# Encoder block: query and value scaling on ScalarE and their bias on GpSimd, key part on VectorE, first scores in four banks, weight turns moved

**Profiler page.** How to read it: one execution, slowest core, us unless ns; L and a number is a source line. 1 busy time by engine, 2 the same in 40 slices (tenths; PEclk the granted TensorE clock), 3 DMA queues, 4 the chain that set the end, 5 groups by cost and what they waited for, 6 DMA issues and landing times.

```text
span 208.5 us, 3896 instructions; the slowest of 8 cores (207.1 to 208.5 us)
## 1 busy us (share of the span) xinstructions
PE 196.6 (94%) x1296; PEld 148.8 (71%) x1301; DVE 167.6 (80%) x460; ACT 147.5 (71%) x280; POOL 72.5 (35%) x95
## 2 busy tenths in 40 slices
PE   7899998999999999999999999999999898897993
PEld 2367857888788888888888878888876655675542
DVE  2689998768899888899888899989965556786572
ACT  3557738976789879999879789879736275446540
POOL 3244894499830166620166565000001111000300
PEclk9999999999999999999999999999999999999999
DMA  3999994200000000000067000000031000000000
GB/s 58 286 266 97 232 334 172 82 2 0 0 3 0 2 0 3 0 2 0 0 185 243 2 2 0 3 2 0 0 95 21 0 5 0 3 0 3 0 0 6
DMA packets 7234, 10.99 MB, mean 53 GB/s; under 512 B 784, under 2 KB 4656, under 8 KB 7088
## 3 DMA queue, kind: packets, MB, share of 16 engines
q1 hardware_dynamic: 6928, 10.64, 19.1%
q10 hardware_dynamic: 288, 0.11, 0.2%
HBM read 10.72 MB, written 0.03 MB: 52 GB/s over the span
## 4 chain that ended last, share of the span: by engine, by line
PE 79%; DVE 10%; DMA 3%; issue 3%; ACT 2%; POOL 1%; SPq 0%; POOLq 0%; DVEq 0%; ACTq 0%
PE ps_s L547 28%; PE ps_o L547 23%; PE mx L547 21%; PE setup L547 4%; DMA xf<-in_ctx 3%; DVE stats L1422 1%; DVE junk L1489 1%; POOL rstd L1821 1%; DVE mv L1428 1%; ACT L1229 1%; DVE Ql L1482 1%; DVE xf L1436 1%; POOL lrs L1915 1%; ACT arena L1325 0%; DVE lst L1584 0%
## 5 line engine op out<-in xcount | busy, mean ns | idle before, releaser
L1204 ACT ACTIVATE prob<-ps_s,maskb 128x512 f32<-128x512 f32 x68 | 46.9, 690 | 6.4 <-PE ps_s L547 5.3
L1210 ACT CAST probh<-prob 128x512 fp32r<-128x512 f32 x68 | 42.2, 620 | 10.1 <-PE ps_o L547 8.2
L1489 DVE CUSTOM_DVE_ANT_0 junk<-mx,maskrow 128x512 bf16<-128x512 f32 x64 | 41.5, 688 | 4.5 <-PE mx L547 4.4
L470 POOL TENSOR_TENSOR probl<-prob,probh 128x512 fp32r<-128x512 f32 x25 | 32.4, 1299 | 21.3 <-ACT probh L1210 21.3
L470 DVE TENSOR_TENSOR probl<-prob,probh 128x512 fp32r<-128x512 f32 x42 | 31.4, 752 | 2.2 <-ACT probh L1210 1.9
L547 PE MATMUL ps_s<-Ql,xTh 128*128 128x512 f32 x68 | 27.3, 402 | 0.0
L547 PE MATMUL mx<-xTh,Qh 128*128 128x512 f32 (+1 forms) x80 | 26.5, 391 | 0.6 <-DVE mxs L1489 0.2
L547 PE MATMUL ps_s<-Qh,xTl 128*128 128x512 f32 x68 | 26.8, 395 | 0.0
L547 PE MATMUL ps_s<-Qh,xTh 128*128 128x512 f32 x68 | 26.8, 394 | 0.0
L547 PE MATMUL ps_o<-probl,xh 128*128 128x512 f32 x63 | 25.5, 405 | 0.0
L547 PE MATMUL ps_o<-probh,xl 128*128 128x512 f32 x63 | 24.7, 393 | 0.0
(11 more groups left out here) (384 smaller groups left out, 363.4 us busy)
## 6 DMA issues: line engine op xcount, KB each, us to landing
w2q<-in_w SPq DMA_DIRECT2D x1, 1152.0 KB, 15.0
xf<-in_ctx SPq DMA_DIRECT2D x2, 512.0 KB, 7.9
xf<-in_ctxT SPq DMA_DIRECT2D x1, 1024.0 KB, 6.0
wkT<-in_ctx SPq DMA_DIRECT2D x1, 1024.0 KB, 8.0
wsq<-in_squares SPq DMA_DIRECT2D x1, 652.0 KB, 9.4
prob<-in_swiglu_out SPq DMA_DIRECT2D x1, 576.0 KB, 5.3
arena<-in_Wkv SPq DMA_DIRECT2D x1, 512.0 KB, 9.9
arena<-in_Wout SPq DMA_DIRECT2D x1, 512.0 KB, 11.3
```

The source lines that it names most:

```text
L470: eng.tensor_tensor(probl[:, n % 3, :], prob[:, n % 3, :], probh[:, n % 3, :].bitcast(F32), ALU.subtract).then_inc(s_pl[low_engine(n)], 1)
L1204: act.activation(prob[:, n % 3, :], ps_s[n % 2][:, :], ACT.Exp, bias=maskb[:, i:i + 1]).then_inc(s_exp, 1)
L1210: act.copy(probh[:, n % 3, :], prob[:, n % 3, :]).then_inc(s_ph, 1)
L1489: mx_done(dve.tensor_tensor_reduce(junk[:, MX_NUMBER[step] % MXB, :], mx[:, :], maskrow[:, 512 * c:512 * c + 512], 1.0, -3.0e38, ALU.add, ...
```

**Old kernel.**

- time, median of 3 runs (lowest to highest): 210.6 us (210.53 to 210.77)
- profiled execution: its own time: 210.25 us
- its span, slowest core (all cores): 208.5 us (207.1 to 208.5)
- busy: PE, DVE, ACT, POOL: 196.6, 167.6, 147.5, 72.5 us
- granted TensorE clock over the encoder's 176 to 198 us: 1.00

**Computes.**

```python
q = x @ Wq.T + bq
k = x @ Wk.T + bk
v = x @ Wv.T + bv
# qm, km, vm: reshaped to (batch * 16, 128, 8), without moving heads apart
att = softmax(einsum('nqd,nkd->nqk', qm, km))
att_out = einsum('nqk,nkd->nqd', att + batch_pos, vm)
att_out = att_out.reshape(b, 128, 128) @ Wo.T + bo
att_block = layer_normalize(att_out + x)
ff = (att_block @ W1.T + b1) @ W2.T + b2
return layer_normalize(ff + att_block)      # x here is itself normalised first
```

**Modification.** ScalarE multiplies the query and the value product by lrs into `padded`, GpSimd adds their bias in place, and VectorE does scale and bias of the keys alone. Key, query and value products each have a bank of their own. The first four score groups have a bank and a maximum of their own (e_s0 to e_s3), the other four stay two to a bank (e_s4, e_s5). Turn 7 comes after the scores instead of before, turns 8 and 9 after e_o, and turns 10 to 14 all after e_ff with one `keep_warm` each. The normalised row, the centred row and a small sum move to other places in VectorE's order; the transposes of e_v follow those of e_p1. Semaphore declarations are left out of the diff.

```diff
@@ -176,7 +176,7 @@
 TAIL_FILLS = (list(ATTENTION_BANK)
               + ["f_hT", "f_log", "f_h0", "f_h1", "f_h2", "f_t0", "f_t1", "f_t2", "f_t3", "f_t4", "f_y"]
               + ["x_hT", "x_s0", "x_s1", "x_p0", "x_p1", "x_p2", "x_o0", "x_o1"]
-              + ["e_hT", "e_qk", "e_value", "e_s0", "e_s1", "e_s2", "e_s3", "e_p0", "e_v", "e_p1", "e_p2", "e_o", "e_oT", "e_zT", "e_wo", "e_ff"]
+              + ["e_hT", "e_key", "e_query", "e_value"] + [f"e_s{i}" for i in range(6)] + ["e_p0", "e_p1", "e_v", "e_p2", "e_o", "e_oT", "e_zT", "e_wo", "e_ff"]
               + ["g_hT", "g_log", "g_h0", "g_h2", "g_h1", "g_t0", "g_t1", "g_t2", "g_t3", "g_t4", "g_y"])
 TAIL_NUMBER = {name: n for n, name in enumerate(TAIL_FILLS)}
 LN_A, LN_F, LN_C, LN_E, LN_Z, LN_Z2, LN_G = range(7)
...
@@ -388,18 +388,23 @@
         c_neg = sem("negated_identity_ready")
         x_all, x_weight = sem("x_smallest_negmax"), sem("x_quarter_weights")
         e_pad = sem("e_padding_zeroed")
-        e_in, e_k, e_q, e_vt = sem("e_padded"), sem("e_keys_turned"), sem("e_queries_turned"), sem("e_values_turned")
+        e_k, e_q, e_vt = sem("e_keys_turned"), sem("e_queries_turned"), sem("e_values_turned")
+        e_scaled, e_biased = sem("e_queries_and_values_scaled"), sem("e_queries_and_values_biased")
         e_res = sem("e_residual_ready")
         e_normal = sem("e_normalised")
         e_max, e_att, e_out = sem("e_negmax"), sem("e_probabilities"), sem("e_token_order")
         g_max, g_tanh, g_silu, g_u, g_shared = sem("g_half_negmax"), sem("g_tanh"), sem("g_silu"), sem("g_silu_gated"), sem("g_shared_silu_scaled")
         x_done = sem("x_finished")
 
-        freed = {"a_o": (a_out, 1), "f_log": (f_exp, 1), "g_log": (g_tanh, 1), "g_h2": (g_silu, 3), "g_h0": (g_silu, 2), "g_h1": (g_silu, 5)}
+        freed = {"a_o": (a_out, 1), "f_log": (f_exp, 1), "g_log": (g_tanh, 1), "g_h2": (g_silu, 3), "g_h0": (g_silu, 2), "g_h1": (g_silu, 5),
+                 "e_query": (e_scaled, 1), "e_value": (e_scaled, 2)}
         for i in range(4):
             freed.update({f"a_s{i}": (a_soft, i + 1), "a_q": (a_mask, 1), "a_k": (a_keys, 1)})
-            freed.update({f"e_s{i}": (e_att, i + 1)})
+
             freed.update({f"f_h{i}": (f_u, min(2 * i + 2, FU)), f"x_s{i}": (x_exp, i + 1)})
+
+        for i in range(6):
+            freed[f"e_s{i}"] = (e_att, i + 1)
 
         def tile(k, i):
             return KT * k + (i + 1) % KT + 1
...
@@ -997,26 +1002,27 @@
             centred_turn("e_hT", "x_o1", P)
             keep_warm(1)
             pe.wait_ge(read["e_hT"], 1)
-            full(mm(start("e_qk")[0:R, 0:2 * P], hT[:, 0:R], wT[:, 4:6, :].rearrange("p s c -> p (s c)")))
-            full(mm(start("e_value")[0:R, 0:P], hT[:, 0:R], wT[:, 6, :]))
+            for name, s in (("e_key", 5), ("e_query", 4), ("e_value", 6)):
+                full(mm(start(name)[0:R, 0:P], hT[:, 0:R], wT[:, s, :]))
             turn(6, 7)
-            keep_warm(2)
+            keep_warm(1, 256)
+            pe.wait_ge(e_k, 1)
+            pe.wait_ge(e_q, 1)
+
+            def scores_of(i, g, n, tl):
+
+                rows, positions = slice(32 * g, 32 * g + 32), slice(P * (2 * i + n), P * (2 * i + n) + P)
+                return mm(tl, W1[rows, positions], W1[rows, 512 + positions.start:512 + positions.stop])
+
+            for n in range(2):
+                for g in range(RG):
+                    full(scores_of(0, g, n, start(f"e_s{2 * n + g}")[:, 0:P]))
+            for g in range(RG):
+                tl = start(f"e_s{4 + g}")
+                scores_of(1, g, 0, tl[:, 0:P])
+                full(scores_of(1, g, 1, tl[:, P:2 * P]))
             turn(7, 8)
             keep_warm(1)
-            pe.wait_ge(e_q, 1)
-            pe.wait_ge(e_k, 1)
-            for half_of_heads in range(2):
-                for g in range(RG):
-                    start(f"e_s{2 * half_of_heads + g}")
-                for n in range(2):
-                    n4 = 2 * half_of_heads + n
-                    for g in range(RG):
-                        rows, positions = slice(32 * g, 32 * g + 32), slice(P * n4, P * n4 + P)
-                        last = mm(bank(f"e_s{2 * half_of_heads + g}")[:, P * n:P * n + P], W1[rows, positions],
-                                  W1[rows, 512 + P * n4:512 + P * n4 + P])
-                        if n == 1:
-                            full(last)
-            turn(8, 10)
 
             def probabilities_turned(name, first, end):
                 tl = start(name)
...
@@ -1024,16 +1030,16 @@
                     last = pe.transpose(tl[:, P * (j - first):P * (j - first) + P], W0[:, P * j:P * j + P], ident)
                 full(last)
 
-            pe.wait_ge(e_att, 2)
+            pe.wait_ge(e_att, 4)
             probabilities_turned("e_p0", 0, 4)
+            pe.wait_ge(e_att, 5)
+            probabilities_turned("e_p1", 4, 6)
             pe.wait_ge(e_vt, 2)
             tl = start("e_v")
             for n4 in range(4):
                 last = pe.transpose(tl[:, R * n4:R * n4 + R], W1[0:R, 1024 + P * n4:1024 + P * n4 + P], ident[0:R, 0:R])
             full(last)
-            pe.wait_ge(e_att, 3)
-            probabilities_turned("e_p1", 4, 6)
-            pe.wait_ge(e_att, 4)
+            pe.wait_ge(e_att, 6)
             probabilities_turned("e_p2", 6, 8)
             tl = start("e_o")
             pe.wait_ge(read["e_v"], 1)
...
@@ -1049,7 +1055,7 @@
                     for g in range(RG):
                         last = mm(tl[R + 32 * g:R + 32 * g + 32, P * n4:P * n4 + P], vk[:, n4, 32 * g:32 * g + 32], relB[:, 4 * g + n4, :])
             full(last)
-            turn(10, 12)
+            turn(8, 10)
             keep_warm(1)
             pe.wait_ge(e_out, 1)
             full(pe.transpose(start("e_oT")[:, 0:R], o128[0:R, :], ident[0:R, 0:R]))
...
@@ -1065,12 +1071,9 @@
             full(mm(start("e_ff")[0:R, 0:P], hT[:, 0:R], wT[:, 8, :]))
 
 
-            turn(12, 13)
-            keep_warm(4)
-            turn(13, 14)
-            keep_warm(4)
-            turn(14, 15)
-            keep_warm(2)
+            for n in range(10, 15):
+                turn(n, n + 1)
+                keep_warm(1)
             pe.wait_ge(h_ready, 1)
             full(pe.transpose(start("g_hT")[:, 0:R], h[0:R, :], ident[0:R, 0:R]))
             keep_warm(2)
...
@@ -1332,24 +1335,37 @@
             act.copy(W1[:, 512:1024], tl[:, :]).then_inc(read["x_p2"], 1)
 
 
-            turn(5, 8)
-            for i in range(2):
+            turn(5, 6)
+            act.wait_ge(ln_rstd, LN_E + 1)
+            act.wait_ge(e_pad, 1)
+            for name, s in (("e_query", 0), ("e_value", 2)):
+                act.mul(padded[:, 16 * s:16 * s + 16, 0:8], filled(act, name)[0:R, 0:P].rearrange("p (c j) -> p c j", j=8),
+                        lrs[0:R, 0:1]).then_inc(e_scaled, 1)
+            turn(6, 7)
+
+            def exp_scores(i, g, n, scores):
+
+                n4, c = 2 * i + n, 4 * i + 2 * g + n
+                return act.activation(W0[:, P * c:P * c + P].rearrange("p (t c) -> p t c", c=HA),
+                                      scores.rearrange("p (c t) -> p t c", c=HA), ACT.Exp,
+                                      bias=s16[:, 0, 4 * g + n4:4 * g + n4 + 1])
+
+            for n in range(2):
                 for g in range(RG):
-                    act.wait_ge(e_max, 2 * i + g + 1)
-                    tl = filled(act, f"e_s{2 * i + g}")
-                    for n in range(2):
-                        n4, c = 2 * i + n, 4 * i + 2 * g + n
-                        ins = act.activation(W0[:, P * c:P * c + P].rearrange("p (t c) -> p t c", c=HA),
-                                             tl[:, P * n:P * n + P].rearrange("p (c t) -> p t c", c=HA), ACT.Exp,
-                                             bias=s16[:, 0, 4 * g + n4:4 * g + n4 + 1])
-                    ins.then_inc(e_att, 1)
+                    act.wait_ge(e_max, 2 * n + g + 1)
+                    exp_scores(0, g, n, filled(act, f"e_s{2 * n + g}")[:, 0:P]).then_inc(e_att, 1)
+            for g in range(RG):
+                act.wait_ge(e_max, 5 + g)
+                tl = filled(act, f"e_s{4 + g}")
+                exp_scores(1, g, 0, tl[:, 0:P])
+                exp_scores(1, g, 1, tl[:, P:2 * P]).then_inc(e_att, 1)
+            act.copy(W2[:, 1536:1792], filled(act, "e_p1")[:, 0:256]).then_inc(read["e_p1"], 1)
             act.copy(vk[:, :, :].rearrange("p n c -> p (n c)"), filled(act, "e_v")[:, 0:4 * R]).then_inc(read["e_v"], 1)
-            act.copy(W2[:, 1536:1792], filled(act, "e_p1")[:, 0:256]).then_inc(read["e_p1"], 1)
-
-            turn(8, 12)
+
+            turn(7, 10)
             act.copy(hT[:, 0:R], filled(act, "e_zT")[:, 0:R]).then_inc(read["e_zT"], 1)
             silu_set()
-            turn(12, 15)
+            turn(10, 15)
             tl = filled(act, "g_log")
             act.wait_ge(g_max, 1)
             act.activation(sc8[:, 1, :], tl[:, 0:E], ACT.Tanh, bias=st[:, 0:1], scale=0.5).then_inc(g_tanh, 1)
...
```

(37 more changed lines are left out.)

**Outcome.** Slower: a run takes 1.1% more time than it did.

The changed kernel took 213.18 us, median of 3 runs (212.25 to 213.6), against 210.6 us: 1.0112 times the time before, 95% interval [1.0082, 1.0143]. It is slower by about 2.6 us, where 210.1 us had been forecast. Ratios, their intervals and the counts of core records (one core in one execution) leave out slow executions, in which a die lost clock or which lay over 1.5% above the fastest of their kernel; each ratio is against executions of the kernel before that were timed along with it.

What follows compares the result with a forecast made beforehand. The prediction took one chain hopping between engines to bound the changed stretch, no engine being full. An earlier e_o was to take 0.5 us off 210.6, giving 210.1 us, range 209.5 to 210.9.

Steps and rivals of the forecast that it cites:

- TensorE was granted 1.00 here: Weight turns after e_ff: TensorE's clock taken as full, turns over about 0.4 us before g_hT, so no cost.
- no engine is full: Where the change acts: one chain hopping between engines sets the end, with no engine fully busy.
- the turns behind e_ff: Five weight turns after e_ff share two banks with 0.59 us copies, end about 0.4 us before g_hT, cost nothing.
- scores 0.4 us sooner: Start of the encoder's scores: queries turned near 184.25, so scores start 0.4 us before the earlier 184.78.
- Key product 0.2 us sooner: Projections ahead of the scores: the 128-column key product comes about 0.2 us sooner.
- Key scaling in 0.30 us: VectorE ahead of the scores: scaling of the keys should take 0.30 us instead of 0.48 for queries and keys.
- GpSimd's addition in 0.5 us: Query bias ahead of the scores: GpSimd's addition estimated at 0.5 us, overlapping the key transpose.
- the rival of 1.3 us each: GpSimd's two additions take 1.3 us each, maxima start 0.7 us late, kernel takes 211.3 us; slower overall given 0.15.
- First exponential 0.75 us sooner: ScalarE after the first maximum: first exponential moves from 185.98 to about 185.2; not all of the 0.75 us survives.
- Last exponential 0.56 us sooner: End of ScalarE's exponentials: eight at 0.29 us end near 187.6 instead of 188.16, despite six maxima instead of four.
- e_o 0.45 to 0.6 us sooner: After the exponentials: two copies on VectorE and two on ScalarE remain, then e_o comes 0.45 to 0.6 us sooner.
- the forecast gain: Whole kernel: 0.5 us off 210.6, with nothing on the chain shortened after e_o.

**Why the prediction was wrong.**

**Main cause.** The change emptied a wait of TensorE: where it waits for the turned queries there had been a turn of weights and three spare products of 512 columns, and there was left one spare product of 256 columns. TensorE was idle for 0.68 us there, and its granted clock fell from 1.00 to 0.50 (2.4 to 1.2 GHz) on all eight cores, in the encoder's stretch of scores, probabilities and e_o, where TensorE at half clock carries the chain. Measured from VectorE's row sum just ahead of the encoder to the last update of the output row, two cores took 26.0 us and the other six 27.16 to 27.61, against 24.97 to 25.00 on the cores of the kernel before, and 24.81 to 24.83 when three spare products of 512 columns were put into the wait of the changed kernel. The whole kernel then took 1.0037 times the time before [1.0000, 1.0074], and 1.0017 times [0.9998, 1.0036] with every such wait of the changed encoder filled, against 1.0112 [1.0082, 1.0143] for the change as it was. The other way round, with the turns and spare products of the change in the kernel before, and all arithmetic as before, the time was 1.0082 times that of before [1.0053, 1.0111] and all eight cores lost clock.

The Trainium skill, page "TensorE: Matmul & The Clock Gate", section "A second HAM failure mode: psum-queue depth-cycling", tells of a kernel whose frequent short idle times between groups of products made the clock swing between its two levels. This case's traces agree that short idle times can do it: with an idle time of 0.47, 0.68 or 0.83 us ahead of the scores the clock fell to half in the encoder on 2, 8 and 8 of 8 cores.

**The step that failed.** The prediction put the clock at nothing: "TensorE was granted 1.00 here" was carried from the profile before to the changed kernel, though the change removed what had kept TensorE busy there. It began from "no engine is full", while the windows of the kernel before show TensorE busy for 1.00 of each microsecond from 183 to 186, with that turn and those spare products. It spoke of the clock only at the turns behind e_ff, which cost nothing indeed: from VectorE's transpose of e_o to the last update of the output row the changed order with three spare products in the wait took 15.53 us (24.81 - 9.28), the kernel before 15.61. The place that mattered was ahead of the scores, where the text counted on scores 0.4 us sooner and never asked what TensorE does until then.

**The terms of the sum, at full clock.** They are read on the changed kernel, and from the probabilities on with three spare products in the wait, which kept its clock at 1.00. They were about right up to the exponentials:

- Key product 0.2 us sooner: 0.28 (scaled from 1.75 instead of 2.03 us after the row sum). Key scaling in 0.30 us: it took 0.34. GpSimd's addition in 0.5 us: it took 0.44 to 0.45, so the rival of 1.3 us each, and with it 211.3 us, did not come about; that the kernel was slower had another reason.
- Scores 0.4 us sooner: 0.22 (3.75 against 3.97 us after the row sum), as VectorE's two transposes took 1.52 us instead of 1.30: the second began only behind GpSimd's addition, which ended near 184.3 on core 3.
- First exponential 0.75 us sooner: 0.61. Last exponential 0.56 us sooner: 0.54 to 0.55.
- e_o 0.45 to 0.6 us sooner: 0.10 (9.28 against 9.38). This term failed too, and even at full clock the end comes only 0.18 us sooner (24.81 against 24.99), not 0.5. Four exponentials are done 5.6 us after the row sum instead of 6.3, but TensorE has by its fixed order turn 7 and a spare product between the last scores and the probabilities, and so starts to turn them at 6.32 us, as late as before (6.37). With turn 7 moved into the wait, TensorE started at 5.85, e_o was read at 8.93 (0.45 sooner) and the end came 0.52 us sooner on the seven cores at full clock: on such a core the forecast gain was there to be had, and the change's own order of turns both blocked it and cost the clock. The kernel as a whole did not get it (1.0004 times the time before [0.9956, 1.0052]), as single cores still fell.

**The size on the whole kernel.** The time is that of the slowest of eight cores, so a fall on single cores is enough. Of the core records of the changed kernel 0 of 24 had a mean clock of 0.997 or more, of the kernel before with the turns and spare products of the change 1 of 32, of the kernel before 304 of 384. The mean spans of the kernel before were 207.5 us for such cores and 209.4 us for cores under 0.988; the changed kernel's were 208.7 us at 0.992 and 210.2 us below that. Such a mean does not tell where a core fell, and the profiled executions show a second place: 14 of their 64 cores, in seven of the eight kernels, fell between 162 and 171 us, in a stage ahead of the encoder that the change does not touch. Falls in the encoder go with the wait ahead of the scores: none on 32 cores of the kernel before, of the changed kernel with three spare products in the wait, with every wait filled, and with all turns and spare products where they had been; one of 8 with turn 7 in the wait.

What stays open: how the idle times of different places add up. With turn 7 in the wait TensorE was nearly full ahead of the scores (busy 0.97 of the microsecond from 183) and one core still fell; no run tells whether one of the remaining small waits did it, and which. That the thinner spare products behind e_ff play a part was not tested by themselves; the falls began before that stretch.

**What to carry to other kernels.**

Before work is moved away from where an engine waits, look up what the engine does in that wait: a full TensorE row in the windows may be full of filler, and a granted clock of 1.00 belongs to that filling, not to the stage. If an engine with a fixed order of instructions has a wait and, later, work that is on no path, try that work in the wait, and not ahead of the next step that the change is meant to speed up; here it brought 0.52 us on a core at full clock, and nothing on the slowest of eight, since single cores still lost clock. On many cores judge by the share of core records that fell, as one core sets the time, and look in the profile where they fell.

**What the runs showed of the hardware.**

- An idle time of 0.68 us ahead of the scores was followed by half clock on all eight cores, one of 0.47 us on two of eight. The fall came at different points of the work on different cores, though all run the same instructions: on core 4 of the changed kernel before its scores, which began at 182.91 (granted clock 0.87 in the microsecond from 182, 0.50 in the next), on core 0 after 186 us, with scores from 183.99 on.
- At half clock a 128x512 bf16 spare product was recorded with 0.63 us instead of 0.38, six fp32 transposes of 128x128 with 1.49 instead of 0.82.
- In kernels with a full encoder, too, single cores lost clock somewhere: 80 of 384 core records of the kernel before were under 0.997. The changed kernel's core 5 shows such a place in a stage that was not changed, in its windows, with TensorE busy for 1.97 of the 2.00 us ahead of it; why it falls there is open:

```profile
162.00:164.00 2.00, 1.97 (x21) 1.32 (x18) 0.85 (x4) 0.41 (x1) 0.00 (x0) 1.00 0.00 0
164.00:166.00 2.00, 2.00 (x13) 1.42 (x15) 1.18 (x6) 0.00 (x0) 0.56 (x1) 0.56 0.00 0
```
